# Hop one's chain from the sums to u, spread over two more slots

### What is the reference?

```python
def _spmm(edge_src, edge_dst, edge_weight, feats, n_nodes):
    msgs = edge_weight[:, None] * feats[edge_src]
    return jax.ops.segment_sum(msgs, edge_dst, num_segments=n_nodes)
...
feats = [x]
cur = x
for _ in range(n_blocks - 1):
    cur = _spmm(edge_src, edge_dst, edge_weight, cur, n_nodes)
    feats.append(cur)
concat = jnp.concatenate(feats, axis=1)
return concat @ shared_weight + output_bias      # _L0_gnn_ref
...
x = _layernorm(x + _L0_gnn_ref(x, src, dst, edge_weight, ...), axis=-1)
```

### What does the change do?

The edge stream's chain behind the sums is spread over two more slots. ScalarE copies the sums of a pair behind its dense share instead of ahead of it, and copies the turned block one pair later. TensorE turns the sums in the odd slot after the sum, instead of in the even slot at its end, and does each product two slots later. VectorE copies u two slots later, at the end of the slot instead of ahead of the dense copy. What is then left over at the end of the 25 steps (three products where there was one, two copies of u where there was one, one copy of a turned block where there was none) is done in the first list step.

```diff
--- before.py
+++ after.py
@@ -1290,11 +1290,11 @@
                     if e < REAL:
                         carry_into(e, q, ps_sum[(e - 1) // 2 % 2][0:1, (q + 1) % 2 * D:((q + 1) % 2 + 1) * D], 16 * a + 16, e == 0,
                                    tiles_counted(e))
+                    if q % 2 == 1 and e >= 5:
+                        copy_c1T((e - 5) // 2)
+                    dense_slot(dense, q)
                     if q % 2 == 0 and e > 0:
                         copy_sums(e // 2 - 1, (q - 2) % Q, 16 * (a if q > 0 else a - 1))
-                    if q % 2 == 1 and e > 2:
-                        copy_c1T(e // 2 - 1)
-                    dense_slot(dense, q)
                     count_tiles(a, q)
 
             each_a_step(step_a)
@@ -1302,6 +1302,8 @@
 
             for l in range(LIST_ALL):
                 for q in range(Q):
+                    if l == 0 and q == 1:
+                        copy_c1T(REAL // 2)
                     dense_slot(list_step(l), q)
 
 
@@ -1566,22 +1568,24 @@
                 pe.matmul(ps_list[:, 64 + FIELDS * k:64 + FIELDS * (k + 1)], to_place[k][:, :], record[place][:, k, :],
                           start=True, stop=True).then_inc(placed, 1)
 
+            assert TILES + 2 - G - 2 == REAL - 1
+
             def step_a(a, dense, place):
                 if isinstance(a, int) and a == 3:
                     pe.wait_ge(tables_ready, 1)
                 for q in range(Q):
                     e = Q * a + q
-                    if q % 2 == 1 and e >= G:
-                        multiply_u(e - G)
+                    if q % 2 == 1 and e >= G + 2:
+                        multiply_u(e - G - 2)
                     dense_slot(dense, q)
                     if q == 1 and a >= 3:
                         count_places(a - 3)
                     if e < REAL:
                         sum_first(e, q)
-                    if q % 2 == 0 and e >= G:
-                        multiply_u(e - G)
-                    if q % 2 == 0 and e > 0:
-                        turn_c1(e // 2 - 1)
+                    if q % 2 == 0 and e >= G + 2:
+                        multiply_u(e - G - 2)
+                    if q % 2 == 1 and e >= 3:
+                        turn_c1((e - 3) // 2)
                     if isinstance(a, int) and a == 0 and q == Q - 2:
                         pe.wait_ge(own_ready, 1)
                         turn_lists([[own_r[:, h, :] for h in range(2)]], lists_turned)
@@ -1597,9 +1601,11 @@
 
             for l in range(LIST_ALL):
                 for q in range(Q):
+                    if l == 0 and q == 1:
+                        multiply_u(TILES + q - G - 2)
                     dense_slot(list_step(l), q)
-                    if l == 0 and q == 0:
-                        multiply_u(REAL - 1)
+                    if l == 0 and q in (0, 2):
+                        multiply_u(TILES + q - G - 2)
                     if l < LIST0 - 1:
                         if q == 1:
                             count_places(A_STEPS + l - 3)
@@ -2134,8 +2140,6 @@
                             select_a(e + 2, q + 2, place)
                     elif not last:
                         select_a(e + 2, q + 2 - Q, (place + 1) % 3)
-                    if q % 2 == 1 and e >= 5:
-                        copy_u((e - 5) // 2, (q - 5) % Q, 16 * (a if q >= 5 else a - 1))
                     dense_copy(dense, q)
                     if not isinstance(a, int) or a >= 2:
                         match_tail(a - 2, q)
@@ -2156,6 +2160,8 @@
                         find_tails(q)
                     if isinstance(a, int) and a == 4:
                         find_node_parts(q)
+                    if q % 2 == 1 and e >= 7:
+                        copy_u((e - 7) // 2, (q - 7) % Q, 16 * (a if q >= 7 else a - 1))
                 if not isinstance(a, int) or a >= 2:
                     rows_found(a - 2, (place + 1) % 3)
 
@@ -2262,8 +2268,6 @@
 
             dense, a = list_step(0), A_STEPS
             for q in range(Q):
-                if q == 1:
-                    copy_u(REAL // 2, Q - G, 16 * (A_STEPS - 1))
                 if q == 0:
                     copy_listed(a - 4)
                 if q == 1:
@@ -2272,6 +2276,8 @@
                 list_slot(a - 3, q)
                 match_tail(a - 2, q)
                 dense_measure(dense, q)
+                if q in (1, 3):
+                    copy_u((TILES + q - 7) // 2, (q - 7) % Q, 16 * (A_STEPS - 1))
             rows_found(a - 2, (a - 2) % 3)
             dense, a = list_step(1), A_STEPS + 1
             for q in range(Q):
```

### What does the profiler show before the change?

The page is one execution under the profiler, slowest core; times in us unless marked ns, Lnnn a source line. Parts: engine busy times, 40 slices in busy tenths (PEclk is TensorE's granted clock), DMA queues, the critical chain, the costliest instruction groups (busy, mean ns, idle before and its releaser), DMA issues.

```text
span 1543.2 us, 30681 instructions
## 1 busy us (share of the span) xinstructions
PE 1410.2 (91%) x7904; PEld 1188.6 (77%) x7904; DVE 1237.8 (80%) x5056; ACT 1043.0 (68%) x2542; POOL 1070.5 (69%) x1046
## 2 busy tenths in 40 slices
PE   7999999999999997679998998988989888888994
PEld 5888888888888875569887777767767776677883
DVE  6877777777777777975647998868999999999774
ACT  4777777777777762343336676756777878787775
POOL 4577777777777754747755787773777777777774
PEclk9999999999999998799999999989999999999997
DMA  8888888889888875366749999988999999999863
GB/s 261 257 263 268 282 277 283 270 270 284 275 276 275 268 234 174 100 194 220 224 147 295 320 329 298 306 240 300 308 336 327 336 324 339 333 329 329 306 224 115
DMA packets 220182, 416.51 MB, mean 270 GB/s; under 512 B 31220, under 2 KB 143341, under 8 KB 220010
## 3 DMA queue, kind: packets, MB, share of 16 engines
q1 hardware_dynamic: 170390, 316.80, 60.6%
q0 software_dynamic: 48624, 97.04, 22.2%
q10 hardware_dynamic: 996, 0.72, 0.2%
HBM read 227.02 MB, written 199.86 MB: 277 GB/s over the span
## 4 chain that ended last, share of the span: by engine, by line
PE 53%; DVE 28%; issue 7%; DMA 4%; ACT 2%; DVEq 1%; POOL 0%; POOLq 0%; SPq 0%; ACTq 0%
PE ps_y L1458 19%; PE ps_u L1554 10%; DVE stats L1822 7%; DVE y_ring L1816 7%; PE ps_sum L1532 5%; PE ps_u L1505 5%; PE ps_xT L1447 5%; DVE sums L2682 3%; PE ps_u L1542 3%; PE ps_sum L1496 1%; DMA listed<-u_rows 1%; DVE cstats L2687 1%; DMA rows_in<-z_list_rows,gather_idx 1%; DVE mean_var L1831 1%; DVE rstd L1827 1%
## 5 line engine op out<-in xcount | busy, mean ns | idle before, releaser
L1458 PE MATMUL ps_y<-w_sb,xT 128*128 128x256 f32 x2704 | 708.0, 390 | 23.6 <-ACT xT L1174 11.6
L1458 PEld LDWEIGHTS ps_y<-w_sb,xT 128*128 128x128 f32 x2704 | 488.9, 195 | 90.7 <-ACT xT L1174 23.6
L1187 ACT ACTIVATE o_ring<-y_ring,shift,rstd 128x256 f32<-128x256 f32 (+1 forms) x782 | 422.0, 590 | 0.0
L1816 DVE TENSOR_TENSOR y_ring<-ps_y,bias 128x512 f32<-128x512 f32 x391 | 268.9, 688 | 83.0 <-PE ps_y L1458 70.3
L1822 DVE BATCH_NORM_STATS2 stats<-y_ring 128x6 f32<-128x256 f32 (+1 forms) x782 | 291.4, 415 | 4.5
L905 POOL DMA_INDIRECT rows_in<-in_x,gather_idx x200 | 201.0, 1005 | 86.5 <-issue 67.3
L905 POOL DMA_INDIRECT tails_found<-tail_keys,table_idx x200 | 200.9, 1004 | 81.2 <-issue 57.8
L909 POOL DMA_INDIRECT out_rows<-u_out,early_node x173 | 178.9, 1034 | 66.0 <-issue 42.4
L905 POOL DMA_INDIRECT rows_in<-out_rows,early_node x160 | 165.9, 1037 | 79.6 <-issue 45.2
L1447 PE MATMUL ps_xT<-ident,x_ring 128*128 128x128 f32 (+1 forms) x1244 | 194.8, 280 | 21.3 <-ACT xT L1174 15.6
L1174 ACT COPY xT<-ps_xT 128x512 f32<-128x512 f32 x284 | 162.4, 572 | 71.8 <-PE ps_xT L1447 70.6
(11 more groups left out here) (355 smaller groups left out, 2226.3 us busy)
## 6 DMA issues: line engine op xcount, KB each, us to landing
x_ring<-in_x SPq DMA_DIRECT2D x195, 512.0 KB, 6.0
out_rows<-o_ring SPq DMA_DIRECT2D x195, 512.0 KB, 4.5
c_rows<-sums SPq DMA_DIRECT2D x49, 512.0 KB
u_rows<-u_out SPq DMA_DIRECT2D x49, 512.0 KB, 5.0
keys_bc<-u_rows SPq DMA_DIRECT2D x21, 512.0 KB, 6.5
listed<-u_rows SPq DMA_DIRECT2D x14, 512.0 KB, 9.6
u_out<-v_list_rows SPq DMA_DIRECT2D x44, 128.0 KB, 5.1
tails_found<-u_rows SPq DMA_DIRECT2D x11, 512.0 KB
```

Source lines behind the costliest of these rows:

```text
L1187: last = act.activation(o_ring[slot][0:rows, r * D:(r + 1) * D], y_ring[k][0:rows, r * D:(r + 1) * D], ACT.Identity, bias=shift[k][0:rows, ...
L1458: last = pe.matmul(ps_y[p % 2][0:rows, r * D:(r + 1) * D], columns_of(p)[0][:, q * P:q * P + rows], w_sb[:, c, :], start=c == 0, stop=c == ...
L1816: dve.tensor_tensor(y_ring[k][0:rows, half * 2 * D:(half + 1) * 2 * D], ps_y[half][0:rows, :], bias2[0:rows, :], ALU.add).then_inc(y_copie ...
```

### How long did it take before?

| | before |
|---|---|
| median of three runs | 1544.19 us (1542.74 to 1544.49) |
| profiled execution, own time / span | 1544.95 / 1543.2 us |
| mean granted TensorE clock | 0.975 |
| PE, PEld busy | 1410.2 us (91%), 1188.6 us (77%) |
| DVE, ACT, POOL busy | 1237.8 us (80%), 1043.0 us (68%), 1070.5 us (69%) |
| chain that ended last, by engine | PE 53%, DVE 28%, issue 7%, DMA 4%, ACT 2% |
| products to u: PE L1554, x788 | 206.2 us busy, 0.0 idle before |
| sums: PE L1532, x394 | 119.6 us busy, 3.2 idle before |
| carry rows: ACT L1238, x218 | 76.8 us busy, 80.0 idle before |
| copies of u: DVE L2046, x80 | 55.3 us busy, 92.0 idle before |

### What happened to the run time?

Slower: a run takes 2.9% more time than it did.

| | before | after |
|---|---|---|
| median | 1543.05 us (8 runs) | 1588.58 us (8 runs, 1584.64 to 1592.29) |
| ratio, 95% interval | 1 | 1.0293 (1.0281 to 1.0306) |
| span of the profiled execution | 1543.2 us | 1584.9 us |
| mean granted clock | 0.975 | 0.978 |

The kernel became 45.5 us slower, by 2.9%. The mean granted clock is not lower after. Nearly all of the loss lies in the 25 steps: the last sum of the edge stream starts at 553.2 us before and at 592.4 us after, 39.2 us later. The store of the finished list, the first DMA that only the end of these steps allows, is issued at 592.3 us before and at 634.7 us after, 42.4 us later, and the span of the profiled execution grew by 41.7 us.

What follows compares the result with a forecast made beforehand. TensorE, busy in 40.00 of 40.00 us in the first hop's 25 steps, was taken to set their pace. The sum was 1544.2 - 0.7 + 0.5 = 1544.0 us, range 1540.5 to 1549.0.

Steps and rivals of the forecast that it cites:

- TensorE has no free time: In the first hop's 25 steps of 8 slots, TensorE was taken as busy in 40.00 of 40.00 us.
- It shortens waits of VectorE and ScalarE, which end nothing. So the long stage should keep its pace.: In the first hop's 25 steps, two more slots for the chain remove no matmul and leave the pace unchanged.
- The strongest way to the slower side: ScalarE's later copy of the sums: TensorE waits some 0.15 us 50 times, ending near 1551 us; slower by over 0.2%: 0.25.
- The two small terms: Products moved into the first list step, 0.7 us faster; carry rows late in the 25 steps, 0.5 us slower.
- The credit of 0.7 us: Two products moved into the first list step end the stage up to 1.7 us earlier; 0.7 us was credited.
- the charge of 0.5 us: In the 25 steps, ScalarE's new order leaves carry rows about 0.2 us slack; some miss it, 0.5 us in all.

### Why was the prediction wrong?

**The main cause.** The change put VectorE's copy of u out of its PSUM bank at the end of VectorE's slot, behind the dense copy, the tail match, the list work and the statistics. All products to u share that one bank, and TensorE's next pair of products has to wait until it is empty. So TensorE, which had been busy without a gap, waits at most pairs, and these waits are nearly all of the 45.5 us. With only this copy put back at the front of its slot, and everything else as changed, the kernel took 1543.96 us (ratio to the kernel before 0.9993, 0.9982 to 1.0005) against 1588.58 us. And with only this copy put last in the kernel before, it took 1633.79 us. That is the cause from both sides.

**"TensorE has no free time."** Right for the steady steps, and it is why the loss came through whole: TensorE was busy in 40.00 of 40.00 us there, so it had no free time in which to make up a gap.

**"It shortens waits of VectorE and ScalarE, which end nothing. So the long stage should keep its pace."** This is the step that failed: TensorE's wait for the emptied bank was put at nothing, and it measured 1.51 us in each steady step of 21.45 us, and more in the first ones. It was right that VectorE's waits ended nothing. But VectorE does not only take from TensorE; its copy also gives something back, the bank. The prediction looked at what starts the copy (the products, now done well ahead) and never at what waits for its end. It took 0.0 us of idle time ahead of the products for a wait that isn't there, while it is a wait with a margin. The timeline of the kernel before shows the margin, at the place of the step where a unit of the dense stream ends too:

```profile
320.02 1.03 PE L1458 MATMUL ps_y<-w_sb,xT 128*128 128x256 f32 x4
...
320.28 0.69 DVE L2046 COPY u_out<-ps_u 128x512 f32<-128x512 f32 x1 [1.47 <-issue]
...
321.09 0.69 DVE L1816 TENSOR_TENSOR y_ring<-ps_y,bias 128x512 f32<-128x512 f32 x1
...
323.14 1.03 PE L1554 MATMUL ps_u<-w_sb,cT 128*128 128x256 f32 x4
...
323.43 0.13 DVE L1836 SCALAR_TENSOR_TENSOR shift<-mean_var,rstd 128x4 f32<-128x4 f32 x1
```

The copy ended at 320.97, 2.2 us ahead of the next product into the bank. VectorE's dense work of that slot ended at 323.56. Taking the copy away from the front does not start that work earlier: the dense copy began 1.07 us behind the start of TensorE's dense product (320.02 to 321.09), and after the change, with no copy of u ahead of it, 1.06 us behind it (319.63 to 320.69). So a copy behind the dense work would end at 323.56 + 0.69 = 324.25. The new order on TensorE moves the turn of the sums in between, which takes 0.44 us, and so gives the product until 323.58. That makes 0.67 us too late; in the trace after, the product at this place comes 0.73 us late. That this wait would appear, and its size here, could have been had from the trace before alone.

**The strongest way to the slower side** was named as ScalarE's order: the copy of the sums (0.57 us) behind the dense work leaves about 0.2 us of slack between the carry row and the sum that needs it, and would cost 7 us if that went. In the change as made it cost nothing: with this copy alone put back ahead, 1588.71 us, and with the copy of u at the front and ScalarE's new order kept, 1543.96 us. But the slack is nearly as thin as was said: in the kernel with the copy of u at the front, a carry row was copied by 303.06 us and its sum began at 303.37, 0.31 us later. When the copy of u stood between the list work and the statistics, the variance came later, the slack was gone, and the kernel took 1558.03 us; with ScalarE's copy of the sums then put back too, it took 1543.56 us. The mechanism was real and waited behind another one.

**The two small terms.** Two of the products moved out of the 25 steps into the first list step, and ScalarE's order was to make some carry rows late. The credit of 0.7 us for the first and the charge of 0.5 us for the second are below what the runs resolve: with the copy of u back at the front, the interval of the ratio, 0.9982 to 1.0005, is 3.5 us wide. Nothing of the credit shows: the store of the list is issued at 592.3 us in that kernel and in the kernel before. With the copy of u left at the front of its slot, the forecast of 1544.0 us would have stood (1543.96 us); as it was, the range, up to 1549.0 us, missed the time by nearly 40 us, and a loss of over 0.2% had been given 1 chance in 4.

### What carries over to other kernels?

When an instruction is moved, write down both of its edges: what it waits for, and who waits for its end, buffers and banks among it. A single bank between two engines, which one fills and the other must empty first, closes a loop, and on an engine that never idles an idle time of 0.0 says nothing of the margin. Read the margin as the distance from the end of the release to the start of the next writer (2.2 us here, where the end of the release moved back by 3.3 us), and hold the move against it. The Trainium skill says in "Perfetto Trace Analysis", section "Matmuls", that independent groups of matmuls should rotate through different PSUM banks so that emptying one overlaps the next group; no run here gives the products a second bank. What the runs show is when a single one must be emptied: last in the slot it cost 45 us (1588.58 us), first in the slot nothing (1543.96 us), and behind the dense copy and the list work nothing either, once ScalarE's copy of the sums stood early too (1543.56 us).

### What did the runs show of the hardware?

In the steady steps TensorE's granted clock stayed at 1.00, the upper of its two levels (2.4 GHz), through these gaps. It was busy in 38.53 of 40.00 us from 460 to 500 us after the change, and with the copy of u last in the kernel before only in 36.06 of 40.00 us from 300 to 340 us, both at 1.00. There the loss is the waits alone.

In the second of the 25 steps it is not quite so. After the change TensorE was busy in only 6.25 of 10.00 us from 50 to 60 us, with the wait of 2.62 us at its end, and in the 20 us behind that the mean granted clock was below 1.00, so for a part of them it was at the lower level (1.2 GHz); the kernel before had 1.00 there. The two stretches after the change, and under them before it:

```profile
60.00:70.00 10.00, 8.19 (x37) 6.25 (x36) 7.12 (x21) 5.31 (x14) 4.99 (x5) 0.92 0.92 321
70.00:80.00 10.00, 9.09 (x46) 7.66 (x46) 7.50 (x20) 3.52 (x11) 1.66 (x2) 0.91 0.18 67
```

```profile
60.00:70.00 10.00, 9.85 (x51) 7.81 (x50) 9.56 (x27) 6.75 (x19) 7.57 (x8) 1.00 0.78 245
70.00:80.00 10.00, 9.25 (x48) 7.69 (x48) 9.76 (x33) 6.28 (x19) 4.52 (x5) 1.00 0.82 260
```

The missing 0.08 of 10 us and 0.09 of 10 us are 1.7 us of full clock, an estimate of what the lower clock added to the change's loss. With the copy of u last in the kernel before, the mean was 0.87 from 60 to 100 us, which by the same estimate is 5.2 us of its 89.5.
